# The odd position of a windowed attention moves from the last tile into the first group, and every tile is attended to one group after its scores

**Profile.** One profiled execution on the slowest core, in us unless ns is written; L12 is line 12 of the kernel. 1 busy time (PEld: TensorE's weight loads), 2 busy tenths in 40 slices (PEclk: granted clock), 3 DMA queues, 4 the chain that ended last, 5 costly groups with the idle time before them and its releaser, 6 DMA issues.

```text
span 121.9 us, 3943 instructions; the slowest of 8 cores (120.0 to 121.9 us)
## 1 busy us (share of the span) xinstructions
PE 105.8 (87%) x1670; PEld 95.3 (78%) x1670; DVE 75.4 (62%) x164; ACT 58.3 (48%) x109; POOL 62.0 (51%) x70
## 2 busy tenths in 40 slices
PE   0010599999999999999999999999999999999990
PEld 0010346889999999888898889999999999887890
DVE  1057749579119840399155946983995699787542
ACT  4036799399750973346773523871641440230200
POOL 7849981220002990089449962890695289162000
PEclk9999999999999999999999999999999999999999
DMA  2999999950002000000000000000000000500464
GB/s 64 215 268 308 322 311 330 328 211 3 5 3 48 6 0 0 5 0 0 5 5 3 0 5 5 0 5 0 5 0 5 5 0 0 202 0 5 194 250 153
DMA packets 3617, 9.98 MB, mean 82 GB/s; under 512 B 560, under 2 KB 1552, under 8 KB 3600
## 3 DMA queue, kind: packets, MB, share of 16 engines
q1 hardware_dynamic: 3600, 9.74, 25.1%
HBM read 7.18 MB, written 2.41 MB: 79 GB/s over the span
## 4 chain that ended last, share of the span: by engine, by line
PE 85%; DMA 8%; DVE 2%; SPq 1%; POOL 0%; issue 0%; ACT 0%; DVEq 0%; ACTq 0%
PE acc L388 32%; PE acc L383 17%; PE acc L385 16%; DMA x_all<-in_x 8%; PE s_bank L402 6%; PE o_bank L421 6%; PE acc L430 5%; PE o_bank L340 3%; DVE raw L633 2%; PE acc L370 1%; SPq L307 1%; POOL rstd L791 0%; ACT w_hi L540 0%; DVE x_all L606 0%; DVE var L693 0%
## 5 line engine op out<-in xcount | busy, mean ns | idle before, releaser
L739 POOL TENSOR_TENSOR probs<-probs,peak 128x384 f32<-128x384 f32 (+1 forms) x13 | 10.8, 832 | 34.4 <-DVE peak L573 34.4
L746 POOL TENSOR_TENSOR p_pair<-probs,inv_pair 128x768 f32<-128x768 f32 (+1 forms) x13 | 19.3, 1484 | 2.2 <-DVE inv_pair L582 0.9
L571 DVE TENSOR_TENSOR probs<-s_bank,mask 128x384 f32<-128x384 f32 (+1 forms) x13 | 7.2, 550 | 18.0 <-PE s_bank L402 18.0
L388 PE MATMUL acc<-x_hi,w_hi 128*128 128x386 f32 (+3 forms) x72 | 17.1, 344 | 0.3 <-ACT w_hi L540 0.3
L388 PE MATMUL acc<-x_lo,w_hi 128*128 128x386 f32 (+3 forms) x72 | 16.9, 344 | 0.0
L388 PE MATMUL acc<-x_hi,w_lo 128*128 128x386 f32 (+3 forms) x72 | 16.8, 341 | 0.0
L496 ACT ACTIVATE k_pair<-acc,k_bias,parity 128x384 f32<-128x384 f32 (+2 forms) x24 | 14.6, 673 | 2.6 <-PE acc L388 2.3
L388 PEld LDWEIGHTS acc<-x_hi,w_hi 128*128 128x128 f32 x72 | 12.7, 189 | 1.2 <-issue 0.5
L388 PEld LDWEIGHTS acc<-x_hi,w_lo 128*128 128x128 f32 x72 | 12.6, 189 | 0.8
L388 PEld LDWEIGHTS acc<-x_lo,w_hi 128*128 128x128 f32 x72 | 12.6, 189 | 0.8
L755 POOL TENSOR_TENSOR x_all<-x_all,v_bias 128x384 f32<-128x384 f32 (+1 forms) x13 | 13.2, 1017 | 0.0
(11 more groups left out here) (89 smaller groups left out, 198.9 us busy)
## 6 DMA issues: line engine op xcount, KB each, us to landing
w_raw<-in_w SPq DMA_DIRECT2D x4, 576.0 KB, 14.5
x_all<-in_x SPq DMA_DIRECT2D x2, 576.0 KB, 7.0
out<-x_all SPq DMA_DIRECT2D x2, 576.0 KB, 3.0
x_all<-in_x SPq DMA_DIRECT2D x2, 512.0 KB, 12.2
x_all<-in_x SPq DMA_DIRECT2D x1, 768.0 KB, 9.8
x_all<-in_x SPq DMA_DIRECT2D x3, 256.0 KB, 12.7
out<-x_all SPq DMA_DIRECT2D x1, 768.0 KB, 3.4
x_all<-in_x SPq DMA_DIRECT2D x1, 432.0 KB, 10.8
```

The costliest lines, as they stand in the source:

```text
L388: mm = pe.matmul(dst, ws[wi][:, KINDS.index(kind), k, e * P:(e + 1) * P], xs[xi][:, k, last - n:last], **flags)
L739: pool.tensor_tensor(p, p, peak[0:n, t % 2, :].unsqueeze(2).to_broadcast([n, H, T]), ALU.subtract).then_inc(shifted, 1)
L746: pool.tensor_tensor(p_pair[t % 2][0:n], probs[t % 2][0:n].unsqueeze(2).to_broadcast([n, H, PAIR, T]), inv_pair[0:n, t % 2].unsqueeze(3).t ...
```

**Starting point.**

- time, median of 3: 123.03 us (122.99 to 123.12)
- profiled execution: time, span of the slowest core: 123.61 us, 121.9 us
- TensorE matmul busy: 105.8 us, 87% of the span
- VectorE, GpSimd, ScalarE busy: 75.4, 62.0, 58.3 us
- chain that ended last: TensorE, DMA, VectorE: 85%, 8%, 2%
- scores (L402), attending (L421) in that chain: 6%, 6%
- granted TensorE clock: 0.997 to 1.000 on all cores

**Computes.**

```python
# x: (4, 32, 98, 384); 12 heads of 32; 32 normalisation groups of 12 channels
v = group_norm(x, G=32)                        # over T, N and a group's channels
qkv = (v @ w_qkv.T)                            # 384 -> 3 * 384
attn = softmax(causal(q @ k.T * 32 ** -0.5))   # over T = 32, for each position and head
x = x + (attn @ v_) @ w_proj.T + b_proj
```

**Patch.** The odd position becomes tile 2, and block 0 has the widths 128, 128, 32, 128. Blocks are 416, 384, 512 and 256 tokens in place of 384, 384, 512 and 288. Group 0 makes the scores of three tiles, the next five groups of two; each group attends to all tiles of the group before. There are seven groups in place of eight. In a group both value products stand ahead of the other fills. The third set of softmax buffers lies in weights that were read already, the odd tile's scores lie in the bank of the attending output, and a buffer's reuse is now found by `slot_of` and `freed_by`. GpSimd normalises both tiles of a pair and then subtracts the bias from the second tile's values.

```diff
-BLOCKS = [3, 3, 4, 3]
-BLOCK_N = [3 * P, 3 * P, 4 * P, 2 * P + T]
+ODD = 2
+WIDTHS = [[P, P, T, P], [P] * 3, [P] * 4, [P] * 2]
+BLOCK_N = [sum(widths) for widths in WIDTHS]
...
-GROUPS = TILES // 2 + 2
-SCORES = [[t for t in (2 * g, 2 * g + 1) if t < TILES] for g in range(GROUPS)]
-ATTENDS = [[t for t in (2 * g - 3, 2 * g - 2) if 0 <= t < TILES] for g in range(GROUPS)]
-FILLS = [[("v", 0, 0)] + kq(1) + [("v", 1, 0)],
-         [("v", 2, 0)] + kq(2)[:3] + [("v", 3, 0)],
-         [("v", 4, 0)] + kq(2)[3:] + [("v", 5, 0)],
-         [("v", 6, 0)] + kq(3)[:3] + [("y", 0, 0), ("v", 7, 0)],
-         [("v", 8, 0)] + kq(3)[3:] + [("y", 0, 1), ("v", 9, 0)],
-         [("v", 10, 0), ("y", 0, 2), ("y", 1, 0), ("y", 1, 1), ("v", 11, 0)],
-         [("y", 1, 2), ("y", 2, 0), ("y", 2, 1)],
-         [("y", 2, 2)] + [("y", 3, e) for e in range(KC)]]
+PAIRS = [[0, 1, ODD]] + [[t, t + 1] for t in range(ODD + 1, TILES, 2)]
+GROUPS = len(PAIRS) + 1
+SCORES = PAIRS + [[]]
+ATTENDS = [[]] + PAIRS
+FILLS = [[("v", 0, 0), ("v", 1, 0)] + kq(1),
+         [("v", 3, 0), ("v", 4, 0)] + kq(2)[:3],
+         [("v", 5, 0), ("v", 6, 0)] + kq(2)[3:],
+         [("v", 7, 0), ("v", 8, 0)] + kq(3)[:3] + [("y", 0, 0)],
+         [("v", 9, 0), ("v", 10, 0)] + kq(3)[3:] + [("y", 0, 1), ("y", 0, 2)],
+         [("v", 11, 0), ("v", 12, 0)] + [("y", 1, e) for e in range(KC)] + [("y", 2, 0), ("y", 2, 1)],
+         [("y", 2, 2)] + [("y", 3, e) for e in range(KC)]]
...
+def slot_of(t):
+    return t if t <= ODD else (t - ODD - 1) % 2
+def freed_by(t):
+    return max([s + 1 for s in range(t) if slot_of(s) == slot_of(t)], default=0)
...
             for g in range(GROUPS):          # VectorE
-                for t in first + second:
+                for t in SCORES[g]:
                     mask_and_peak(t)
                 for t in ATTENDS[g]:
                     split_lo(t)
-                for t in first:
-                    sum_and_invert(t)
-                if 0 < g < GROUPS - 1:
-                    turn_p(2 * g - 1)
-                for t in second:
-                    sum_and_invert(t)
-                for t in first:
+                for t in SCORES[g]:
+                    sum_and_invert(t)
+                for t in SCORES[g]:
                     turn_p(t)
...
                 if g == 0:                   # GpSimd, after the shifts
                     pool.wait_ge(v_bias_spread, 16 * (QUADS - 1))
-                    bias_v(LAST)
-                if g > 0:
-                    bias_v(2 * g - 1)
-                for t in SCORES[g][:1]:
-                    normalise_p(t)
-                if g < GROUPS - 2:
-                    bias_v(2 * g)
-                for t in SCORES[g][1:]:
+                    bias_v(ODD)
+                bias_v(SCORES[g][0])
+                for t in SCORES[g]:
                     normalise_p(t)
+                bias_v(SCORES[g][1])
                 if g == 1:
                     pool.wait_ge(wp_hi, 1)
```

More of the change, by code:

```diff
@@ L35 @@
 FULL = OWN // QUADS
-BLOCKS = [3, 3, 4, 3]
-NB = len(BLOCKS)
-TILES = sum(BLOCKS)
-BLOCK_N = [3 * P, 3 * P, 4 * P, 2 * P + T]
-BLOCK_END = [3, 6, 10, TILES]
+ODD = 2
+WIDTHS = [[P, P, T, P], [P] * 3, [P] * 4, [P] * 2]
+NB = len(WIDTHS)
+BLOCK_N = [sum(widths) for widths in WIDTHS]
+BLOCK_END = [sum(len(widths) for widths in WIDTHS[:b + 1]) for b in range(NB)]
+TILES = BLOCK_END[-1]
 BLOCK_MAX = max(BLOCK_N)
 assert FULL * QUADS + 1 == OWN and TILES == FULL + 1 and sum(BLOCK_N) == OWN_TOKENS
-TILE = [(b, j * P, min(P, BLOCK_N[b] - j * P)) for b in range(NB) for j in range(BLOCKS[b])]
-LAST = TILES - 1
+TILE = [(b, sum(WIDTHS[b][:j]), WIDTHS[b][j]) for b in range(NB) for j in range(len(WIDTHS[b]))]
 PIECE_W = [KC * n for n in BLOCK_N] + [1024, 1024, 512, 512, 512, 480, 368, 272]
@@ L81, in kq @@
     return [(kind, b, e) for kind in "kq" for e in range(KC)]
-PROLOGUE = kq(0) + [("v", LAST, 0)]
-GROUPS = TILES // 2 + 2
-SCORES = [[t for t in (2 * g, 2 * g + 1) if t < TILES] for g in range(GROUPS)]
-ATTENDS = [[t for t in (2 * g - 3, 2 * g - 2) if 0 <= t < TILES] for g in range(GROUPS)]
-FILLS = [[("v", 0, 0)] + kq(1) + [("v", 1, 0)],
-         [("v", 2, 0)] + kq(2)[:3] + [("v", 3, 0)],
-         [("v", 4, 0)] + kq(2)[3:] + [("v", 5, 0)],
-         [("v", 6, 0)] + kq(3)[:3] + [("y", 0, 0), ("v", 7, 0)],
-         [("v", 8, 0)] + kq(3)[3:] + [("y", 0, 1), ("v", 9, 0)],
-         [("v", 10, 0), ("y", 0, 2), ("y", 1, 0), ("y", 1, 1), ("v", 11, 0)],
-         [("y", 1, 2), ("y", 2, 0), ("y", 2, 1)],
+PROLOGUE = kq(0) + [("v", ODD, 0)]
+PAIRS = [[0, 1, ODD]] + [[t, t + 1] for t in range(ODD + 1, TILES, 2)]
[8 more added lines that the diff above has]
+         [("v", 11, 0), ("v", 12, 0)] + [("y", 1, e) for e in range(KC)] + [("y", 2, 0), ("y", 2, 1)],
          [("y", 2, 2)] + [("y", 3, e) for e in range(KC)]]
@@ L101 @@
 Y_ORDER = [u for u in ORDER if u[0] == "y"]
-KEPT_ORDER = [u for u in ORDER if u[0] != "y" and u != ("v", LAST, 0)]
+KEPT_ORDER = [u for u in ORDER if u[0] != "y" and u != ("v", ODD, 0)]
+BIASED_ORDER = [ODD] + [t for t in range(TILES) if t != ODD]
 LAST_HALF = BLOCK_N[-1] // 2
@@ L135, in added_count, with group_of, tiles_through @@
     return Y_ORDER.index(unit) + 1
+def group_of(t):
+    return next(g for g in range(GROUPS) if t in SCORES[g])
+def tiles_through(lists, g):
+    return sum(len(tiles) for tiles in lists[:g + 1])
+def slot_of(t):
+    return t if t <= ODD else (t - ODD - 1) % 2
+def freed_by(t):
+    return max([s + 1 for s in range(t) if slot_of(s) == slot_of(t)], default=0)
 def windowed_norm_attention_kernel(nc, x, w, b_proj, out):
@@ L158, in windowed_norm_attention_kernel @@
         qT = [spare[:, KC * BLOCK_MAX * i:KC * BLOCK_MAX * (i + 1)].rearrange("p (k n) -> p k n", k=KC) for i in range(2)]
-        v = [spare[:, 2 * KC * BLOCK_MAX + C * i:2 * KC * BLOCK_MAX + C * (i + 1)] for i in range(4)]
+        v = [spare[:, 2 * KC * BLOCK_MAX + C * i:2 * KC * BLOCK_MAX + C * (i + 1)] for i in range(3)]
         k_pair = [sb(f"k_pair{i}", [P, KC, BLOCK_MAX // T, PAIR, T]) for i in range(2)]
@@ L166, in windowed_norm_attention_kernel @@
         oT = [[sb(f"oT_{s}{i}", [P, KC, max(BLOCK_N[i::OTS])], F32R) for s in ("hi", "lo")] for i in range(OTS)]
[L167 to L170, removed]
+        old_w = w_raw[0:T, 0:3, :, :].rearrange("p w k c -> p (w k c)")
+        probs.append(old_w[:, 0:H * T].rearrange("p (h k) -> p h k", h=H))
+        p_pair.append(old_w[:, H * T:3 * H * T].rearrange("p (h s t) -> p h s t", h=H, s=PAIR))
+        pT_pair.append(old_w[:, 3 * H * T:5 * H * T].rearrange("p (h s t) -> p h s t", h=H, s=PAIR))
+        peak = sb("peak", [P, 3, H])
+        total = sb("total", [P, 3, H])
+        inv_total = sb("inv_total", [P, 3, H])
+        inv_pair = sb("inv_pair", [P, 3, H, PAIR])
         mask = sb("mask", [P, PAIR, T])
@@ L185, in windowed_norm_attention_kernel @@
         below_ref = sb("below_ref", [P, 1])
-        moments = sb("moments", [P, 1 + SUMS_WIDE])
+        moments = p_pair[1][:, :, :, :].rearrange("p h s t -> p (h s t)")[:, 0:1 + SUMS_WIDE]
         sums = sb("sums", [P, len(SUMMED), SUMS_WIDE])
@@ L211, in v_of @@
         def v_of(t):
-            return v[3 if t == LAST else t % 3]
+            return v[slot_of(t)]
         x_loaded = [sem(f"x_loaded{i}") for i in range(PIECES)]
@@ L297, in o_parts, with s_parts @@
         def o_parts(t):
-            n, at = TILE[t][2], t % 2 * KC * HALF
-            return o_bank[:, 0:max(1, n // HALF), at:at + KC * HALF].rearrange("p r (c n) -> p r c n", c=KC)[:, :, :, 0:min(n, HALF)]
+            n, at = TILE[t][2], slot_of(t) * KC * HALF
+            wide = min(n, HALF)
+            return o_bank[:, 0:max(1, n // HALF), at:at + KC * wide].rearrange("p r (c n) -> p r c n", c=KC)
+        def s_parts(t):
+            banks, at = (o_bank, 0) if t == ODD else (s_bank, slot_of(t) * KC * HALF)
+            return banks[:, :, at:at + KC * HALF].rearrange("p r (c m) -> p c r m", c=KC)
         block = ctx.enter_context(nc.Block())
@@ L349, in product @@
                         pe.wait_ge(y_added, added_count(before))
-                    elif before == ("v", LAST, 0):
+                    elif before == ("v", ODD, 0):
                         pe.wait_ge(tail_added, 2)
@@ L363, in product @@
                     pe.wait_ge(mean_split, 1)
-                if unit == ("v", LAST, 0):
+                if unit == ("v", ODD, 0):
                     pe.wait_ge(tail_step, 4)
@@ L395, in score @@
                 pe.wait_ge(kept, kept_count(("q", b, KC - 1)))
-                wait(pe, masked, t // 2 * 2)
+                wait(pe, masked, tiles_through(SCORES, group_of(t) - 1))
                 for c in range(KC):
@@ L400, in score @@
                             at = slice(HALF * r, HALF * r + HALF)
-                            to = t % 2 * KC * HALF + c * HALF
-                            mm = pe.matmul(s_bank[T * q:T * q + T, r, to:to + HALF],
+                            mm = pe.matmul(s_parts(t)[T * q:T * q + T, c, r, :],
```

(68 more changed lines are left out.)

**Forecast.** The prediction took TensorE's own work to bound the kernel from 24.6 to 119.0 us. Savings of 0.25 to 0.3 and 0.2 us made about 0.5 less, against a possible 0.1 cost: 122.55 us, range 122.1 to 123.1.

**Outcome.** Change in run time: +13.1%.

The changed kernel takes 139.08 us (median of 6 runs, 138.58 to 140.84) against 122.95 us of the kernel before: a ratio of 1.131, 95% interval 1.127 to 1.135. On the profiled core the span is 137.0 us.

The account below looks back on a forecast made before the run.

Parts of the forecast that it names:

- TensorE's own work bounds the stretch: From 24.6 to 119.0 us TensorE runs almost without a gap; other engines matter only if they hand something over late.
- The strongest way to a slower kernel: Group 3: TensorE waits because the chain giving a pair's probabilities is a further 2 us late; 123.7 us, slower given 0.12.
- just in time: Group 2: both tiles' probabilities, needed one group later, were expected barely ready; before, normalisation ended at 72.06, attend at 74.07.
- the weight copy: Group 2: the copy for the projection weight was to come about 0.9 us later, behind a wide key product.
- the change of order behind it: GpSimd in group 2: one bias subtraction moves behind the normalisation, offsetting the later weight copy; no separate size given.
- One group less saves 0.5 us: On TensorE's path: 0.25 to 0.3 us from the odd scores plus 0.2 from one switch, about 0.5 us less.
- The saved switch: First product after the small matmuls takes 1.78 us, later ones 1.57; one group less saves 0.2 us.
- the odd tile's scores: Alone in group 6 they take 0.40 us; inside a run of 108 matmuls they should add 0.15, saving 0.25 to 0.3.
- The last two full tiles: At the end, low parts take 1.02 us instead of 0.72, using up the last 512-column product's cover; may cost 0.1 us.

**Why the prediction was wrong.**

**The main cause of the loss is the supply of instructions to TensorE.** The forecast was 122.55 us, 0.5 us faster; the kernel took 139.08, 16 us more than before. TensorE's instructions arrive in 16 KB blocks, one for 256 places (instructions) of its stream. The scores and attending matmuls of a group are 384 places used up in 2.3 us. The change took out a group and put the odd position's matmuls elsewhere, and so moved the ends of the blocks to where, in groups 1 to 5, a whole block was used up among the small matmuls; the next block's transfer began only after they had started, and TensorE stood 1.4 to 2.6 us in each group (9.8 us on the profiled core), lost 4.4 us more to a lower clock behind three of the gaps, and 0.7 us on the small matmuls around them. Moved by 104 places with 26 small matmuls on zeros at the start, the same changed kernel took 124.40 us without a gap; moved by a whole block it took 140.06; and the kernel before, moved by 172 places, took 134.35 us with four such gaps.

Point by point:

- *TensorE's own work bounds the stretch, and other engines matter only if they hand something over late.* This step failed. It takes the instructions themselves as always there, so their supply stands in the sum at nothing; it cost 9.8 us in gaps and 4.4 us of clock behind them on the profiled core. In groups 2 and 3 of the profile before TensorE had no gap because one of a group's two blocks came about 2 us ahead of the small matmuls; with another count of instructions ahead of them, none of that held.
- *The strongest way to a slower kernel was a chain of probabilities 2 us late in group 3, 123.7 us.* Not what happened, and how a delay of 2 us comes to 123.7 was not worked out. That chain was on time: the last transpose ended at 78.58 us and the attending began at 81.76. The spare 3.2 us are partly luck, as TensorE's own delays made 2.2 of them; in the changed kernel moved by 104 places and with the last query of group 2 made earlier, which has neither gap nor wait, 0.7 us were left (75.34 against 76.01), which is the "just in time" that was forecast. It is also the estimate that came out best: the weight copy moved by about 1 us against the scores (0.9 forecast), and the change of order behind it held.
- *One group less saves 0.5 us.* Mis-sized. With the gaps and the query's wait removed, the stretch from the first product to the last addition took 94.06 us against 94.32: 0.26 us. The saved switch is real: small matmuls give way to products seven times in place of eight, about 0.2 us each. But the odd tile's scores, forecast at 0.15 us inside a longer run, cost 0.25 (1.38 against 1.13 us for group 0's scores), and group 1's scores took 1.38 in place of 1.17. With 0.2 for the switch, 0.15 for the odd scores (0.40 less 0.25) and 0.21 lost in group 1, these make 0.14; the rest of the 0.26 is not assigned.
- *The last two full tiles might cost 0.1 us at the end.* They cost nothing: their low parts ended 0.19 us before the product that needs them. The forecast time also leaves this 0.1 out (123.03 less 0.5 plus 0.1 is 122.63, not 122.55), which is nothing beside the miss of 16 us.
- *Not seen:* with both value products ahead of the others, the last query of group 2 is the last product of its group, and the next group's scores waited 0.78 us for it. Moving one value product behind the queries removed that wait. The wait also held back a block of instructions: at 80 places moved it left a gap of 1.86 us in that group, 0.91 with the query earlier, none when the block ended 4 places ahead of the waiting matmul.

What stays open: that version without gap or wait took 124.15 us, still 1 us more than the kernel before, although its products and attention take 0.26 us less. On the mean of the cores its profile has 0.37 us more at the start and 0.33 in the last stores, 0.4 us net; the rest is a wider spread of the cores (the slowest lies 1.0 to 1.4 us above the mean in its four runs, 0.6 to 0.9 in five of the six runs of the kernel before beside them). What causes either is not shown.

**What to carry to other kernels.**

Where runs of many small matmuls stand between large ones, count what they use of the instruction stream as well as their time: a kernel without gaps can owe that to where its blocks of instructions end, and any edit ahead of them can undo it. When a change costs far more than any wait in the profile explains, look for idle time that ends in "issue" at equal distances in the stream and hold it against the instruction queue's transfers; a few small matmuls on zeros at the start, tried on the old kernel as well, tell it from a late hand-over. Keep waits out of the places just ahead of such runs, since they also hold back the next block.

**What the runs showed of the hardware that was not expected.**

- From the start of a 16 KB transfer to the first matmul behind the gap it took 2 to 3 us (in the changed kernel 67.0 to 67.5 until 69.64 and 81.5 to 82.0 until 84.31; moved by 80 places 75.25 to 75.75 until 78.30), though one block of small matmuls lasts 1.5 us.
- TensorE's stream runs only a short way past a matmul that waits: in the changed kernel moved by 80 places an end of block 20 places behind it was not reached until the wait was over (over at 74.70 us, transfer from 75.25 or later; with the query made earlier, over at 74.42, transfer from 75.28 or later). In the kernel before, an end 14 places behind the first score of group 3 was reached in time: its transfer began by 70.9 us, while the query for those scores was kept at 72.02.
- A gap of about 2 us can be followed by a stretch at the lower clock, 1.2 GHz (behind group 1's gap of 1.88 us the granted clock was 0.51 of the full 2.4 GHz from 56.0 to 59.5 us), but need not be: a core with gaps of up to 2.3 us kept 1.000 throughout.
